# Attention output by eight wider matmuls a head group, and tanh ahead of the exponentials in every fourth step

**Profile.** The page is one execution under the profiler, slowest core; times in us unless marked ns, Lnnn a source line. Parts: engine busy times, 40 slices in busy tenths (PEclk is TensorE's granted clock), DMA queues, the critical chain, the costliest instruction groups (busy, mean ns, idle before and its releaser), DMA issues.

```text
span 1341.1 us, 26080 instructions
## 1 busy us (share of the span) xinstructions
PE 1221.9 (91%) x7308; PEld 602.7 (45%) x7308; DVE 1110.1 (83%) x2206; ACT 757.0 (56%) x1587; POOL 1042.6 (78%) x972
## 2 busy tenths in 40 slices
PE   0455559999999999999999999999999999999998
PEld 0233334444444444444444444444444444444443
DVE  7889878888888888888888888888888888876554
ACT  1577865556656556555555655665655655553222
POOL 3888997888888887888888878888888888865553
PEclk9975769999999999999999999999999999999999
DMA  9845754666666655656565565566665666654222
GB/s 315 315 113 132 178 94 97 130 127 131 135 139 131 132 127 120 136 128 131 131 136 128 126 129 125 128 135 139 131 133 128 121 137 131 125 121 95 63 63 56
DMA packets 467318, 177.40 MB, mean 132 GB/s; under 512 B 431936, under 2 KB 436416, under 8 KB 466240
## 3 DMA queue, kind: packets, MB, share of 16 engines
q1 hardware_dynamic: 467264, 176.77, 59.0%
HBM read 55.05 MB, written 16.78 MB: 54 GB/s over the span
## 4 chain that ended last, share of the span: by engine, by line
PE 82%; DVE 1%; POOL 1%; issue 0%; ACT 0%; DMA 0%; DVEq 0%; POOLq 0%; SPq 0%; ACTq 0%
PE bk_acc L710 8%; PE bk_gate L710 8%; PE bk_gate L712 8%; PE bk_acc L712 8%; PE bk_acc L711 8%; PE bk_gate L711 8%; PE bk_up L712 8%; PE bk_up L711 8%; PE bk_up L710 8%; PE bk_s L672 2%; PE bk_row L710 2%; PE bk_row L712 2%; PE bk_row L711 2%; PE bk_qo L712 1%; PE bk_qo L711 1%; PE bk_qo L710 1%
## 5 line engine op out<-in xcount | busy, mean ns | idle before, releaser
L785 ACT ACTIVATE bk_ht<-area 128x512 f32<-128x512 f32 x127 | 76.4, 602 | 286.5 <-POOL area L996 286.5
L978 POOL TENSOR_TENSOR area<-area 128x512 f16<-128x512 f32 x127 | 147.0, 1157 | 99.4 <-ACT area L831 99.4
L973 POOL TENSOR_TENSOR area<-area 128x512 f32<-128x512 f32 x127 | 134.5, 1059 | 106.3 <-DVE area L1171 106.0
L710 PE MATMUL bk_acc<-down_t,area 128*128 128x512 f16 x512 | 194.2, 379 | 2.1 <-DMA area<-area 2.1
L710 PE MATMUL bk_gate<-gate_t,area 128*128 128x512 f16 x512 | 194.9, 381 | 1.4 <-DVE area L1189 0.8
L711 PE MATMUL bk_gate<-gate_t,area 128*128 128x512 f16 x512 | 194.7, 380 | 0.0
L712 PE MATMUL bk_gate<-gate_t,area 128*128 128x512 f16 x512 | 194.7, 380 | 0.0
L711 PE MATMUL bk_acc<-down_t,area 128*128 128x512 f16 x512 | 194.2, 379 | 0.0
L712 PE MATMUL bk_acc<-down_t,area 128*128 128x512 f16 x512 | 194.2, 379 | 0.0
L712 PE MATMUL bk_up<-up_t,area 128*128 128x512 f16 x512 | 193.8, 378 | 0.0
L710 PE MATMUL bk_up<-up_t,area 128*128 128x512 f16 x512 | 193.8, 378 | 0.0
(11 more groups left out here) (212 smaller groups left out, 2771.4 us busy)
## 6 DMA issues: line engine op xcount, KB each, us to landing
area<-in_x_dram SPq DMA_DIRECT2D x64, 256.0 KB, 2.8
area<-area SPq DMA_TRANSPOSE x577, 3.1
x_scratch<-area SPq DMA_DIRECT2D x32, 256.0 KB, 2.2
area<-x_scratch SPq DMA_DIRECT2D x32, 256.0 KB, 2.9
out_dram<-area SPq DMA_DIRECT2D x32, 256.0 KB, 2.2
gate_t<-in_L_ffn_gate_w_dram SPq DMA_DIRECT2D x4, 1024.0 KB, 9.5
up_t<-in_L_ffn_up_w_dram SPq DMA_DIRECT2D x1, 4096.0 KB, 19.2
down_t<-in_L_ffn_down_w_dram SPq DMA_DIRECT2D x1, 4096.0 KB, 21.1
```

The source lines that it names most:

```text
L710: pe.matmul(dst, lhs_hi, rhs_hi, start=start, stop=False)
L973: nc.gpsimd.tensor_tensor(blocks(hd), blocks(yq[(c - 1) % 2]), spread(hm[(c - 1) % 2], NB), ALU.mult).then_inc(hd_ready, 1)
L978: nc.gpsimd.tensor_tensor(hdp[:, 1, :], hd, hdp[:, 0, :], ALU.subtract).then_inc(hlo_ready, 1)
```

**Starting point.**

| what | value |
|---|---|
| median of 3 runs (lowest, highest) | 1344.54 us (1344.29, 1346.33) |
| profiled execution: its time, its span | 1342.86 us, 1341.1 us |
| granted TensorE clock, mean | 0.968 |
| PE busy | 1221.9 us, 91% |
| DVE busy | 1110.1 us, 83% |
| POOL busy | 1042.6 us, 78% |
| ACT busy | 757.0 us, 56% |
| chain that ended last, PE's share | 82% |
| DVE reciprocal of the four sums (L1222), one near 706 us | 0.17 us for 4 elements |
| ACT exponentials (L795) near 730 us | 1.28 us for four, after 0.80 us idle for L1113 |

**Computes.**

```python
def reference(x, ctx, q_norm_w, k_norm_w, w_out, gate_w, up_w, down_w):
    # attention: q from layernorm(x), k and v from ctx (128 x 128 a batch)
    scores = einsum('bgnqd,bgkd->bgnqk', qg, k) * scale      # causal mask
    attn = softmax(scores, axis=-1)
    out = einsum('bgnqk,bgkd->bgnqd', attn, v)
    x = x + out @ w_out.T
    # feed-forward on h = layernorm(x)
    gate = mx_linear(h, gate_w)
    up = mx_linear(h, up_w)
    return x + mx_linear(silu(gate) * up, down_w)
```

**Change tried.** The high part and the rest of v lie side by side, 66 columns, so that one matmul multiplies the high part of the exponentials with both; a second adds the rest of the exponentials by the high part of v. That makes eight matmuls a step in place of twelve. The two halves of 33 columns are then added on DVE by a reduction into another part of the same bank, ahead of the reciprocal. Leading steps keep the twelve. In steps with `kc % 4 == 3` ACT does the tanh of the gate ahead of the four exponentials.

```diff
-        vpart = [[carve16(136)[:, 0:NK * KD].rearrange("p (g d) -> p g d", d=KD) for _ in range(2)]
-                 for _ in range(2)]
+        vboth = [carve16(NK * 68).rearrange("p (g d) -> p g d", d=68) for _ in range(2)]
+        vpart = [(both[:, :, 0:KD], both[:, :, KD:2 * KD]) for both in vboth]
...
-        o_ps = bk_qo[:, 352:352 + NR * 36].rearrange("p (h d) -> p h d", d=36)
+        o_ps = bk_qo[:, 0:NR * 68].rearrange("p (h d) -> p h d", d=68)
+        osum = bk_qo[:, 288:288 + NR * 34].rearrange("p (h d) -> p h d", d=34)[:, :, 0:KD]
...
+        def leading(b, c):
+
+            return isinstance(b, int) and b + c < 0
...
                     for n in range(NR):
-                        last = three(o_ps[:, n, 0:KD], tile[:, n, :], tile[:, NR + n, :],
-                                     vh[:, u, :], vl[:, u, :], True, True)
+                        if leading(b, c):
+                            last = three(o_ps[:, n, 0:KD], tile[:, n, :], tile[:, NR + n, :],
+                                         vh[:, u, :], vl[:, u, :], True, True)
+                        else:
+                            pe.matmul(o_ps[:, n, 0:2 * KD], tile[:, n, :], both[:, 0:2 * KD],
+                                      start=n == 0, stop=False, skip_group_check=True)
+                            last = pe.matmul(o_ps[:, n, 0:KD], tile[:, NR + n, :], both[:, 0:KD],
+                                             start=False, stop=n == NR - 1, skip_group_check=True)
...
+                if kc % 4 == 3:
+                    gate_tanh()
+                    exponentials()
+                else:
+                    exponentials()
+                    gate_tanh()
...
                 if unit(4):
+                    u = (kc - 4) % 4
+                    total = o_ps if leading(b, c) else osum
                     ge(v, o_ready, b + kc - 3)
                     ge(v, ao_ready, b + kc - 4)
-                    v.reciprocal(rsum.unsqueeze(2), o_ps[:, :, HD:KD]).then_inc(rsum_ready, 1)
...
+                    if not leading(b, c):
+                        v.tensor_reduce(osum, o_ps[:, :, 0:2 * KD].rearrange("p h (w d) -> p h d w", w=2), AX,
+                                        ALU.add).then_inc(osum_ready, 1)
+                        ge(v, osum_ready, b + c + 1)
+                    v.reciprocal(rsum.unsqueeze(2), total[:, :, HD:KD]).then_inc(rsum_ready, 1)
                     if u == 0:
                         ge(v, aol_ready, b + kc - 4 - 4)
+                        v.sem_inc(v_waited, 1)
+                    ge(v, rsum_ready, b + kc - 3)
...
-                                    o_ps[:, :, 0:HD], rsum.unsqueeze(2).broadcast_to([P, NR, HD]), ALU.mult
+                                    total[:, :, 0:HD], rsum.unsqueeze(2).broadcast_to([P, NR, HD]), ALU.mult
                                     ).then_inc(ao_ready, 1)
```

More of the change, by code:

```diff
@@ L266, in bass_xattn_ffn @@
         o_ready = sem("o_ready")
+        osum_ready = sem("osum_ready")
         rsum_ready = sem("rsum_ready")
@@ L661, in others @@
                     vh, vl = vpart[((kc - 4) // 4) % 2]
+                    both = vboth[((kc - 4) // 4) % 2][:, u, :]
                     for n in range(NR):
-                        last = three(o_ps[:, n, 0:KD], tile[:, n, :], tile[:, NR + n, :],
-                                     vh[:, u, :], vl[:, u, :], True, True)
+                        if leading(b, c):
[6 more added lines that the diff above has]
+                                             start=False, stop=n == NR - 1, skip_group_check=True)
                     last.then_inc(o_ready, 1)
@@ L790, in first, with exponentials, gate_tanh @@
                     nc.scalar.activation(aop[:, 0, :], ao[((kc - 8) // 4) % 2], ACT.Copy).then_inc(aoh_ready, 4)
[L792 to L802, removed]
+                def exponentials():
+                    if unit(2):
+                        ge(act, nmax_ready, b + kc - 1)
+                        for n in range(NR):
+                            last = nc.scalar.activation(sm[kc % 2][:, n, :], sm[kc % 2][:, n, :], ACT.Exp,
+                                                        bias=nmax[kc % 2][:, n:n + 1])
+                        last.then_inc(p_ready, 1)
+                def gate_tanh():
+                    if ffn_live(b, c):
+                        ge(act, g_ready, b + c + 1)
+                        ge(act, h_ready, b + c)
+                        nc.scalar.activation(th, bk_gate[:], ACT.Tanh, scale=FTH).then_inc(th_ready, 1)
+                if kc % 4 == 3:
[4 more added lines that the diff above has]
+                    gate_tanh()
                 if unit(2):
@@ L1219, in rest @@
                 if unit(4):
+                    u = (kc - 4) % 4
+                    total = o_ps if leading(b, c) else osum
                     ge(v, o_ready, b + kc - 3)
                     ge(v, ao_ready, b + kc - 4)
-                    v.reciprocal(rsum.unsqueeze(2), o_ps[:, :, HD:KD]).then_inc(rsum_ready, 1)
-                if unit(4):
-                    u = (kc - 4) % 4
-                    ge(v, rsum_ready, b + kc - 3)
+                    if not leading(b, c):
[3 more added lines that the diff above has]
+                    v.reciprocal(rsum.unsqueeze(2), total[:, :, HD:KD]).then_inc(rsum_ready, 1)
                     if u == 0:
                         ge(v, aol_ready, b + kc - 4 - 4)
+                        v.sem_inc(v_waited, 1)
+                    ge(v, rsum_ready, b + kc - 3)
                     v.tensor_tensor(ao[((kc - 4) // 4) % 2][:, u * P:(u + 1) * P].rearrange("p (h d) -> p h d", d=HD),
-                                    o_ps[:, :, 0:HD], rsum.unsqueeze(2).broadcast_to([P, NR, HD]), ALU.mult
+                                    total[:, :, 0:HD], rsum.unsqueeze(2).broadcast_to([P, NR, HD]), ALU.mult
                                     ).then_inc(ao_ready, 1)
```

**Effect.** Slower: a run takes 0.69% more time than it did.

The kernel takes 1354.32 us (median of 6 runs, 1353.27 to 1355.27) against 1344.87 us before (6 runs): ratio 1.0069, 95% interval 1.0058 to 1.0080. It is slower by 9.4 us, 0.7%. The profiled execution took 1355.22 us, its span is 1353.4 us.

The account below looks back on a forecast made before the run. PE bounded the kernel before; DVE's loop with POOL and ACT would take over: 35.1 + 0.9 = 36.0 us, 0.5 us more a period, 14 us over 29 periods, giving 1358 us, range 1343 to 1366.

Parts of the forecast that it names:

- forecast period of 36.0 us: Four steady steps: DVE's closed loop of 35.1 us plus 0.9 us of reductions, 0.5 us more than before.
- PE saves 0.09 us a step: PE's matmul block: four of twelve narrow matmuls go at 25 ns each, four wide ones cost some 3 ns more each.
- some 10 us if nothing else bound: PE over 29 periods: saving 0.36 us a period would give 10 us were PE the only bound.
- The reduction costs 0.45 us: DVE, ahead of the reciprocal: 264 elements a step, estimated between 0.69 us (512-wide) and 0.17 us (4 elements).
- The loop of DVE, POOL and ACT beside PE: Closed loop over a period: about 35.1 us long, its only slack against PE DVE's 0.43 us wait for the up product.
- Two of the four reductions: Two in DVE's gapless part add 0.9 us a period; step 0's falls into a 1.40 us wait, step 3's is paid.
- The early tanh pays for the reduction of the step it stands in: Step 3: tanh ahead of the exponentials removes DVE's 0.59 us wait, covering that reduction; the exponentials lose nothing.
- The prediction's case against itself: DVE and POOL operations shorten when shifted, so PE stays the bound and its saving shows: about 1336 us; chance of faster 0.16.
- PE's saving would not help: Whole kernel: DVE's loop takes over from PE as the bound, so PE's 0.36 us a period does not come through.

**Why the prediction was right in its time, and where its steps were wrong.**

The main cause of the slowdown is one race for the SBUF port that DVE and POOL share. The added reductions bring one DVE operation, the split of the normed x (512 elements, once in a period of four steps), to the edge of the moment at which POOL takes the port for its next product. In every second period POOL comes first: the split takes 1.68 us in place of 0.69, the DVE operation that frees the bank of the scores comes later, PE waits about 0.7 us for it, and the period lasts 36.70 us in place of 35.58. With all reductions kept and only a one-element addition put behind that split, the ratio to the kernel before fell from 1.0069 to 0.9992 (1342.8 us). With half of the reductions kept, the ratio was 0.9975; one more one-element addition ahead of the split raised it to 1.0079 (1354.5 us).

- The forecast was 1358 us in 1343 to 1366, slower; measured were 1354.3 us. The direction and the range held, and so did the outline: PE stops being the bound, and a loop through DVE, POOL and ACT takes over. That the forecast period of 36.0 us lies so near the measured mean of 36.14 is luck. Both terms that gave it, a loop of 35.1 us and 0.9 us for two reductions, were wrong: the loop was 0.5 us longer, the two reductions cost nothing, and a race that the sum did not hold added 1.11 us to every second period.
- PE saves 0.09 us a step. This was nearly right: the block of twelve matmuls took 0.30 us, the eight take 0.22. That it would give some 10 us if nothing else bound could not be seen, as the loop did bind: with no reduction at all the kernel took 1342.2 us, a gain of 0.1%.
- The reduction costs 0.45 us. This was right: it is 0.43 us long, and the next start comes 0.46 later.
- The loop of DVE, POOL and ACT beside PE was said to be 35.1 us long, with the 0.43 us that DVE waited for PE in one period as its slack. This is the first step that failed. Without any reduction the loop was 35.62 us long, against 35.73 with PE as the bound: 0.1 us of slack. One period was read, of 35.48 us, and it was not the mean; before the change periods of 35.3 and 36.0 us alternate and some of 36.4 come between, with a mean of 35.73.
- Two of the four reductions were said to lie in the part of DVE without gaps and to cost 0.9 us a period, the other two nothing. This is the second step that failed. With the two in the gapless part alone the kernel took 1340.8 us, with the other two alone 1341.4 us, both slightly faster than before. Operations back to back were read as work without slack, but their durations hold waits for the port: in the period followed, the split took 1.16 us without the reduction and 0.69 with it, and ended at the same time.
- The early tanh pays for the reduction of the step it stands in. This was right in kind: with tanh back behind the exponentials the kernel took 1358.6 us, some 4 us more. DVE's wait for tanh, 0.59 us in the period read before, is gone from the trace.
- The prediction's case against itself was that operations of DVE and POOL shorten when they shift against each other. That is what decides here, only against the kernel: in every second period the shift makes the split longer. With the split moved ahead of the one-element addition it turns the other way, and nearly the whole loss is back.
- PE's saving would not help. This was nearly right: with the twelve matmuls back and the reduction kept, the ratio was 1.0092 against 1.0069, and the steady periods were equal.

The kernel before loses this race too, in two of its steady periods (the split takes 1.67 and 1.60 us there), but PE, busy without a gap from 300 to 1200 us, shows no wait for it.

What stays open is why the race is lost in every second period only. In both kinds of period the one-element addition just ahead of the split starts 5.09 us after the mark from which periods are counted here (DVE's addition of the attention output to x), and the high part that ACT writes for the split is complete at 4.62; yet the split follows the addition after 0.11 us in one kind and after 0.24 in the other. So neither earlier DVE work nor that high part decides it. The four kernels that lose the race lose it in the same one of two periods, and the loop body has eight steps, so its two halves may issue a little differently; but with the reductions of steps 1 and 2 alone the split follows after about 0.1 us in every steady period, so the halves alone do not decide it either, and no run tests more. Nor did a run keep three reductions, so which of the last two tips the race is not known.

**What to carry to other kernels.**

Where DVE and POOL both run operations with two SBUF operands, a duration in the trace can hold a wait for the other: the split waited up to 1.0 us, against an operation of 1.16. Look at the shortest time that the same line takes anywhere (0.69 us here): what is above it was waiting in this kernel, so it is slack or loss. Take several periods before a slack is read off, and look for a pair whose starts lie within 0.1 us; putting a one-element operation behind the large one was worth 10 us by the ratios (1.0069 to 0.9992).

**What the runs showed of the hardware.**

- A matmul block with a new 128x128 stationary operand each time moved on every 25 ns at 33 columns (twelve in 0.30 us) and about 27 ns at the mean of 66 and 33 columns (eight in 0.22 us), at the granted clock of 1.00. Four matmuls less were worth 0.08 us.
- A reduction from a bank into the same bank, 264 elements in and 132 out, took 0.43 us, each time.
- One DVE operation of 512 elements took 0.69, 0.97, 1.16 or 1.68 us, by when it started against POOL's. One of 640 elements took 0.77, about 1.30 or 1.77 us.
- The start times of the trace do not settle a race closer than about 0.05 us: DVE's addition of 640 elements was noted 0.05 us behind POOL's product and still went first (0.77 us, POOL's 1.83 in place of 1.16).
- One more DVE operation of one element in a period of 35.6 us made the kernel 1% slower, by way of that race.
